# A selective-scan block: the scan coefficients computed in three parts between VectorE's scan steps, their transposes moved into the output product, and the turned output copied ahead of the normalisation

### What does this kernel compute?

```python
# x (128, 128, 512), t_emb (128, 1024); D_INNER = 1024, D_STATE = 16
xr, gate = split(x @ W_in.T, 2)
xc = silu(causal_conv4(xr + t_emb[:, None, :], W_conv) + b_conv)
xn = (xc - mean(xc)) / sqrt(var(xc) + 1e-5) * ln_g + ln_b
Bm, Cm, dt = split(xn @ W_xproj.T, 3)
dt = tanh(dt @ W_dt.T + b_dt) * 0.01
Ad = 1.0 + dt * (-tanh(A_log))
Bd = Bm * minimum(norm(xn), 1.0)
for each token:                      # h: (batch, 16, 1024)
    h = clip(h * Ad[:, :, None] + Bd[:, :, None] * xn[:, None, :], -10, 10)
    y = einsum('bd,bdh->bh', Cm, h)
out = x + ((y + D * xn) * silu(gate)) @ W_out.T
```

### Which lines change?

`coefficients` is cut into three functions with the same instructions. `decays` (reduce, scale, four running products) stands after update pair 4, ahead of `add_residual`; `input_coefs` (reciprocal, the four products for `lhc`, the scaled inputs) after pair 5; `limits_and_wd` (limits, carry, `wd`) after pair 6. Before, `add_residual` stood after pair 4 and all of the coefficients after pair 5. On TensorE the three transposes `turn_coefs` move from behind `spread` 5 to between parts 2 and 3 of the output product. On ScalarE the two copies of the turned output, `copy_yg`, now stand ahead of `normalise`.

```diff
@@ TensorE
                         project_out(2, T, j, c)
+                        turn_coefs(U, j, c)
                         project_out(3, T, j, c)
                         spread(T, 5, j, None)
-                        turn_coefs(U, j, c)
                         gate(0, 0, KD, j, c)
@@ ScalarE
                         scale_last(q, f)
-                        normalise(U, 1 - j)
                         copy_yg(0, T)
                         copy_yg(1, T)
+                        normalise(U, 1 - j)
                         scale_taps(f"xrA.{j}", q, f, c)
@@ VectorE
-            def coefficients(U, p, j, c):
+            def decays(U, p, j, c):
...
                     nc.vector.tensor_tensor(pp[p][:, :, t], prev, adv[:, :, t], ALU.mult).then_inc(coef_step, 1)
+
+            def input_coefs(U, p, j, c):
...
                 dve.wait_ge(coef_step, n0 + 6)
                 nc.vector.reciprocal(ip[:], pp[p][:].rearrange("p g t -> p (g t)")).then_inc(coef_step, 1)
...
+
+            def limits_and_wd(U, p, j, c):
...
                 nc.vector.tensor_scalar(lim[p][:, 0, :], ip[:], CLIP, None, ALU.mult)
...
@@ VectorE, in the loop over pairs m
                             if m == 4:
-                                add_residual(T, j, c)
-                            if m == 5:
                                 if j == 1:
                                     with dve.If(k == CPS - 1):
                                         dve.wait_ge(coef_done, U)
                                         nc.vector.memset(pcar[:], 1.0).then_inc(decay_reset, 1)
                                         dve.wait_ge(decay_reset, s + 1)
                                         apart(dve)
-                                coefficients(U, 1 - j, j, c)
+                                decays(U, 1 - j, j, c)
+                                add_residual(T, j, c)
+                            if m == 5:
+                                input_coefs(U, 1 - j, j, c)
+                            if m == 6:
+                                limits_and_wd(U, 1 - j, j, c)
```

More of the change, by code:

```diff
@@ L842, in coefficients @@
                     nc.vector.tensor_tensor(pp[p][:, :, t], prev, adv[:, :, t], ALU.mult).then_inc(coef_step, 1)
+            def input_coefs(U, p, j, c):
+                bank, _ = bank_use(f"sm.{j}", c)
+                ps = wb[bank]
+                n0 = 9 * U
                 dve.wait_ge(coef_step, n0 + 6)
@@ L854, in coefficients @@
                                         ALU.mult).then_inc(coef_step, 1)
+            def limits_and_wd(U, p, j, c):
+                bank, _ = bank_use(f"sm.{j}", c)
+                bq = wb[bank][:, 2 * P:3 * P]
+                n0 = 9 * U
                 nc.vector.tensor_scalar(lim[p][:, 0, :], ip[:], CLIP, None, ALU.mult)
@@ L936, in _ @@
             expand(0)
-            coefficients(0, 0, 1, None)
+            decays(0, 0, 1, None)
+            input_coefs(0, 0, 1, None)
+            limits_and_wd(0, 0, 1, None)
             with dve.Fori(0, SETS) as s:
```

### Where does the old version spend its time?

How to read it: one execution, slowest core, us unless ns; L and a number is a source line. 1 busy time by engine, 2 the same in 40 slices (tenths; PEclk the granted TensorE clock), 3 DMA queues, 4 the chain that set the end, 5 groups by cost and what they waited for, 6 DMA issues and landing times. The chain is left out here.

```text
span 5194.2 us, 90613 instructions
## 1 busy us (share of the span) xinstructions
PE 4932.2 (95%) x26735; PEld 2779.9 (54%) x26735; DVE 3737.6 (72%) x6206; ACT 2511.0 (48%) x6186; POOL 3041.6 (59%) x2610
## 2 busy tenths in 40 slices
PE   5999999999999999999999999999999999999998
PEld 4555555555555555555555555555555555555554
DVE  3777777777777777777767777777776777777776
ACT  4445445545444554454445445544544454454454
POOL 4556656655565565566556655655665566556555
PEclk7999999999999999999999999999999999999999
DMA  2121121121112112212211121121111211211221
GB/s 96 70 70 59 70 73 59 67 73 62 64 63 71 69 63 70 70 62 71 69 59 64 63 73 67 63 70 70 63 69 59 71 63 64 74 65 63 71 69 60
DMA packets 192028, 348.26 MB, mean 67 GB/s; under 512 B 33280, under 2 KB 100352, under 8 KB 191760
## 3 DMA queue, kind: packets, MB, share of 16 engines
q1 hardware_dynamic: 192016, 348.12, 19.3%
HBM read 111.27 MB, written 33.82 MB: 28 GB/s over the span
## 5 line engine op out<-in xcount | busy, mean ns | idle before, releaser
L874 DVE CUSTOM_DVE_ANT_0 st<-px,st,lim 128x1024 f32<-128x1024 f32 x2048 | 2654.9, 1338 | 695.1 <-issue 613.8
L425 PE MATMUL py<-st,lhc 128*32 128x512 f32 x8208 | 986.9, 598 | 62.4 <-DVE yt_lo L885 62.4
L711 POOL TENSOR_TENSOR nmean<-sums 128x1 f32<-128x1 f32 x129 | 25.1, 194 | 1723.9 <-ACT xn L583 1723.9
L345 PE MATMUL wb<-xt,win 128*128 128x256 f32 x4192 | 1006.3, 389 | 9.5 <-ACT later L571 9.4
L702 POOL TENSOR_TENSOR tap<-tap,later 128x512 f32<-128x512 f32 x786 | 964.8, 1228 | 49.3 <-ACT later L571 7.9
L378 PE MATMUL wb<-win,xg 128*128 128x512 f32 x2048 | 955.6, 599 | 0.0
L411 PE MATMUL px<-stack,cf 32*128 32x512 f32 x4096 | 752.6, 444 | 141.8 <-DVE st L874 141.8
L345 PEld LDWEIGHTS wb<-xt,win 128*128 128x128 f32 x4192 | 776.4, 193 | 149.5 <-issue 46.9
L571 ACT ACTIVATE later<-wb,wc 128x256 f32<-128x256 f32 x1572 | 652.0, 510 | 0.0
L411 PEld LDWEIGHTS px<-stack,cf 32*128 32x128 f32 x4096 | 303.9, 183 | 642.5 <-DVE st L874 365.6
L605 ACT ACTIVATE sg<-wb 128x512 f32<-128x512 f32 x256 | 152.9, 597 | 983.5 <-PE wb L378 982.8
(11 more groups left out here) (96 smaller groups left out, 5596.2 us busy)
## 6 DMA issues: line engine op xcount, KB each, us to landing
stack<-xhi SPq DMA_DIRECT2D x1032, 128.0 KB, 2.0
stack<-xn SPq DMA_DIRECT2D x516, 128.0 KB, 2.0
xt<-in_xT SPq DMA_DIRECT2D x66, 512.0 KB, 3.9
xg<-in_xT SPq DMA_DIRECT2D x129, 256.0 KB, 3.0
res<-in_xtok SPq DMA_DIRECT2D x129, 256.0 KB, 2.6
out<-res SPq DMA_DIRECT2D x129, 256.0 KB, 3.4
win<-in_w_in SPq DMA_DIRECT2D x1, 4096.0 KB, 12.4
st<-in_w_out SPq DMA_DIRECT2D x1, 2048.0 KB, 17.8
```

The source lines that it names most:

```text
L345: mm = nc.tensor.matmul(wb[bank][:, part * CH:(part + 1) * CH], win[:, kd, blk * P:(blk + 1) * P], xt[:, kd, :], start=(kd == 0), stop=(kd ...
L425: mm = nc.tensor.matmul(py[g * BSET:(g + 1) * BSET, h * HALF:(h + 1) * HALF], lhc[p][:, g, t, :], st[t % 2][:, g, h * HALF:(h + 1) * HALF] ...
L874: nc.vector._custom_dve(ADD_SAT, out=st[t % 2][:, g, :], in0=px[i % 2][:], in1=st[1 - t % 2][:, g, :], s0=lim[p][:, 0, col:col + 1], s1=li ...
```

### What were the times without the change?

| what | value |
| --- | --- |
| time, median of 3 runs | 5196.3 us (5195.28 to 5197.31) |
| the profiled execution's own time | 5196.06 us |
| span of its profile | 5194.2 us |
| TensorE matmuls (PE) | 4932.2 us busy, 95% |
| VectorE (DVE) | 3737.6 us busy, 72% |
| GpSimd (POOL) | 3041.6 us busy, 59% |
| ScalarE (ACT) | 2511.0 us busy, 48% |
| mean granted clock of TensorE, share of full speed | 0.989 |

### What was predicted before the run?

TensorE, busy for 95% of the span and waiting only for VectorE, was taken to bound the kernel. The terms 115 + 62 - 40 - 5, about 130 us less, gave 5066 us, range 5030 to 5105.

### Did it help?

Change in run time: -1.2%.

The changed kernel takes 5132.11 us (median of four runs, 5129.7 to 5132.64) against 5195.89 us before on the same chip: a ratio of 0.9878, with a 95% interval of 0.9866 to 0.989. It is 63.8 us faster. The forecast was 5066 us in a range of 5030 to 5105, so the direction was right and the time missed.

What follows compares the result with a forecast made beforehand.

Steps and rivals of the forecast that it cites:

- the spread's wait: TensorE's last spread in each tile waits for update pair 6: some 115 us, 0.9 us a tile, would go.
- The margin: Update pair 6, with about 1.1 us of the 3.4 us block ahead, would end some 0.7 us before TensorE asks.
- the contraction's wait: TensorE's first contraction of a tile waits 0.5 us for the turned output's low part; 62 us in all would go.
- the residual sum behind the decays: The residual sum, now following the decays, would make the gate product wait 0.2 to 0.4 us a tile, near 40 us.
- the transposes' cushion: TensorE's transposes, a 0.4 us cushion before the gate product, would now stand ahead of the output product's last part.
- The step that failed: Normalisation on ScalarE moves back about 1 us; GpSimd's chain behind it still reaches the expansion in time, at no cost.
- The second small term: Turning the coefficients later on TensorE would cost perhaps 5 us over the run.

### Why was the prediction right in its direction and wrong in its size?

The main cause of the measured 63.8 us: two waits of TensorE on VectorE that recurred in every tile, 115.1 us at the last spread and 61.6 us at the first contraction, are gone, and 107.3 us were given back in two others, 85.2 us at the gate product (for the residual sum) and 22.1 us at the transposes of `wd`. More than half of what was given back, 57.7 us, has one source: a VectorE product of 128 x 16 that is held until a GpSimd instruction ends. With that product moved to ScalarE the kernel took 5075.6 us instead of 5132.1, and the gate product's wait fell from 85.2 to 27.5 us. (The two times come from two series, in which the kernel before took 5192.5 and 5195.9 us, so that what the hold costs the kernel is 53 to 57 us.)

- That the spread's wait would go when less than the whole coefficient block stands ahead of update pair 6 was right: 115 us were forecast, 115.1 measured. The margin was not: pair 6 was to end 0.7 us before TensorE asks, and it ends 0.12 us before the last spread starts. The part of the block ahead of it takes 0.8 us, not the 1.1 us forecast (3032.66 to 3033.45 in the tile read), but pair 6 now starts only when the spread before it is there, after 1.33 us of idle time.
- That the contraction's wait would go with the copies ahead of the normalisation was right: 62 us forecast, 61.6 measured. With the copies ahead of the normalisation as the only edit the kernel took 5131.7 us against 5192.5.
- That the residual sum behind the decays, with the transposes' cushion moved, would cost 0.2 to 0.4 us a tile, near 40 us, was the right mechanism: where nothing else delays it, the gate product's wait is 27.5 us, 0.21 us a tile, and VectorE waits for the transposes before it starts the decays (1.09 us in the tile read with the product on ScalarE). The place of the sum and that of the transposes were not tried apart. In the changed kernel the term measured 85.2 us, 0.67 us a tile.
- The step that failed is the sentence that GpSimd's chain, moved back by about a microsecond, still reaches the expansion (VectorE's small products behind update pair 3) in time, so that nothing was put down for it. The norm does arrive in time: 3.0 us of waiting for it in the whole run. But the chain goes on behind the norm with a subtraction of 2.36 us, and VectorE's small product ran 2.10 us beside it where it had run 0.62 before. Pair 4 started 1.5 us later than it would have with the 0.62 us of before, and its end, not the transposes, now released the decays. The two instructions moved towards each other by 1.47 us: 1.0 us because GpSimd's chain came later, and 0.5 us because VectorE came earlier, with the contraction's wait gone. The hold was already to be read in the trace of before: in the tile shown the product ended 0.03 us after that subtraction, having begun 1.77 us after it, and in all 129 tiles it ended 27 to 34 ns after the GpSimd instruction under way.
- The hold is shown in two ways. With the subtraction moved behind the first convolution, and VectorE's program untouched, the product's mean fell from 2104 to 949 ns and the time to 5076.0 us. With ScalarE's old order put back it fell to 626 ns and the gate product's wait to 27.6 us, though the contraction's wait of 61.8 us came back (5145.0 us).
- The Trainium skill, page "SBUF — State Buffer", section "Who interferes with whom", says that VectorE's second pair of ports into SBUF is the one that GpSimd uses, that whoever issues first has the pair for a whole instruction while the other side is blocked, and that a `tensor_scalar` can take it when its operands meet the conditions of a two-port mode. By that rule the product waits for the rest of the subtraction; the trace agrees, with the ends 0.04 us apart in the tile read.
- The second small term was mis-sized: the later turn of the coefficients was put at 5 us for the run. The transposes of `wd` wait about 0.18 us in every tile for limits and `wd` behind pair 6, 22.1 us more than before.
- The sum with the terms as measured is 115.1 + 61.6 - 85.2 - 22.1 - 4.9 (TensorE busy longer) = 64.5 us, and the span shrank by 63.4 us. With the held product on ScalarE and all else as changed the kernel took 5075.6 us, which lies inside the forecast range of 5030 to 5105.
- The two parts do not add up: ScalarE's order alone gave 60.7 us, the split alone 47.4 us, both together 63.8 us. The first delays pair 4 by the hold, and the second takes away the idle time of 2.0 us between pair 4 and the residual sum in which that delay had been free: with ScalarE's order alone this idle time fell by 1.48 us a tile, as much as the product grew. What the few microseconds of longer matmul time are (the first product of a pair behind the moved transposes has a mean of 433 ns instead of 422, the gate product 605 instead of 599) was not tried.

### What carries over to other kernels?

When an edit moves the start of GpSimd work, or of VectorE work beside it, look at what small SBUF-to-SBUF instructions of VectorE now fall beside GpSimd's, and compare where they end: a product of 16 columns that takes 2.1 us and ends when a GpSimd instruction does is waiting, though the profile counts it as busy. Its shortest duration is no safe measure of a free one: the 343 ns of before ended 31 ns behind a GpSimd instruction as well. Where two edits both spend the same idle time of an engine, run each alone as well, since their gains don't add. A held instruction on the path can be moved to an engine that waits anyway (here 0.29 us on ScalarE for 53 to 57 us of the kernel), or a short GpSimd instruction can be put where the long one was.

### What did the runs show of the hardware that was not expected?

- The hold never shows as idle time. The product of 128 x 16 is counted as 271.4 us of VectorE's busy time in the changed kernel and 80.2 us before, for the same work, while GpSimd's subtraction keeps its 2.36 us in both.
- The product ran beside a GpSimd instruction in every tile, so no trace shows its own free duration. Another product of 128 x 16 on VectorE, SBUF to SBUF, which scales the clipping limits (L867), ran alone in 128 of its 129 cases, at 160 to 169 ns. The one that began beside a GpSimd instruction took 800 ns and ended 32 ns behind it. With only ScalarE's order changed, nine of the 129 began beside one, and took 371 to 797 ns. The two products in the changed kernel (shortest, median and longest duration in ns):

```profile
L817 DVE TENSOR_SCALAR q<-q,nrm x129: 1180/2096/2268, 80.5 to 5090.3; 128x16 f32<-128x16 f32 x129
L867 DVE TENSOR_SCALAR lim<-ip x129: 160/165/800, 93.6 to 5105.8; 128x16 f32<-128x16 f32 x129
```

- A `tensor_scalar` is not always held. The eight products of 48 columns with the mask, which read contiguous columns and write strided ones, last 248 to 265 ns through the whole run, also where GpSimd's subtraction runs beside all eight of them, as in the kernel with the product on ScalarE (3028.89 to 3030.34, beside a subtraction from 3028.17 to 3030.53). Which property of the two forms makes the difference was not tried.
